# One of 32 adjacency chunks in each block multiplied unsplit in fp32, and the first skip rows loaded earlier

### Which function is being tuned?

```python
x = x + gnn(layernorm(x), adj)      # x: 8192 x 128, adj: 8192 x 8192, all fp32
x = x + ffn(layernorm(x))
# gnn(X, A): s = sigmoid(w)[:, None]; s * relu((A @ X) @ W_agg) + (1 - s) * X
# ffn: H = gelu(x @ W1 + b1), 512 wide; probs = softmax(H @ Wg + bg) over 8 experts;
#      out = probs[e] * (H @ Wd[e] + bd[e]) of the expert e with the largest prob
```

### What was edited?

Chunk 7 of blocks 1 to 15 is neither copied nor subtracted. TensorE multiplies it in fp32 from the raw ring with the two tiles xk, which GpSimd writes once, in block 0, ahead of its tiles of the fourth group. The split rings are counted by split chunks, and chunk 7's raw buffer is released by TensorE. The rows of x for the skip of block 0 are loaded ahead of chunk 32, where they were loaded behind chunk 34. The table's scratch `cmp` moves into memory that is free by then.

```diff
+FULL = 7
+def splits(t):
+    return sum(1 for i in range(CHUNKS, t) if i % CHUNKS != FULL)
+SPLIT = [t for t in range(CHUNKS, TICKS) if t % CHUNKS != FULL]
...
+        xk = sb("xk", [P, JB, C])
-        cmp = sb("cmp", [1, ETM, E])
...
# SyncE
-                if old >= CHUNKS:
-                    sp.wait_ge(adj_lo, old - CHUNKS + 1)
+                elif old >= CHUNKS and old % CHUNKS == FULL:
+                    sp.wait_ge(adj_mm, old + 1)
+                elif old >= CHUNKS:
+                    sp.wait_ge(adj_lo, splits(old + 1))
...
+            last = max(n for n in range(UNITS) if n % XB == 0)
+            sp.wait_ge(su_xn, (last + 1) * 2)
+            sp.wait_ge(su_xn_pool, (last + 1) * 2)
+            nc.sync.dma_start(xb[:, 0], x[:, 0]).then_inc(xs_in, 16)
             for t in range(CHUNKS, END):
                 if t < TICKS:
                     load(t)
-                if t == CHUNKS + CPU:
-                    sp.wait_ge(su_xn, UNITS * 2)
-                    sp.wait_ge(su_xn_pool, UNITS * 2)
-                    nc.sync.dma_start(xb[:, 0], x[:, 0]).then_inc(xs_in, 16)
...
# GpSimd, block 0
+                if n == FULL // CPU:
+                    for i in range(JB):
+                        k = FULL * JB + i - t0
+                        nc.gpsimd.tensor_scalar(xk[:, i, :], x_set[n % XB][:, k, :], mv1[:, t0 + k, 0:1],
+                                                rs1[:, t0 + k:t0 + k + 1], ALU.subtract, ALU.mult).then_inc(xk_done, 1)
...
# ScalarE
             def split(t):
+                if t % CHUNKS == FULL:
+                    return
+                n = splits(t)
                 act.wait_ge(raw_in[t % RAW], 16 * (t // RAW + 1))
-                if t >= CHUNKS + RING:
-                    act.wait_ge(adj_mm, t - RING + 1)
-                nc.scalar.activation(a_hi[:, t % RING], raw[:, t % RAW], ACT.Copy).then_inc(adj_hi, 1)
+                if n >= RING:
+                    act.wait_ge(adj_mm, SPLIT[n - RING] + 1)
+                nc.scalar.activation(a_hi[:, n % RING], raw[:, t % RAW], ACT.Copy).then_inc(adj_hi, 1)
...
# VectorE
             def split(t):
-                dve.wait_ge(adj_hi, t - CHUNKS + 1)
-                nc.vector.tensor_tensor(a_lo[:, t % RING], raw[:, t % RAW], a_hi[:, t % RING].bitcast(F32),
+                if t % CHUNKS == FULL:
+                    return
+                n = splits(t)
+                dve.wait_ge(adj_hi, n + 1)
+                nc.vector.tensor_tensor(a_lo[:, n % RING], raw[:, t % RAW], a_hi[:, n % RING].bitcast(F32),
                                         ALU.subtract).then_inc(adj_lo, 1)
...
# TensorE
+                if c == FULL:
+                    pe.wait_ge(xk_done, JB)
+                    pe.wait_ge(raw_in[t % RAW], 16 * (t // RAW + 1))
+                    for q in range(JB):
+                        mm = nc.tensor.matmul(agg[B % 2][:], xk[:, q, :], raw[:, t % RAW, q, :], start=False, stop=False)
+                    mm.then_inc(adj_mm, 1)
+                    return
+                i = splits(t)
+                pe.wait_ge(adj_lo, i + 1)
```

More of the change, by code:

```diff
@@ L228, in build @@
         assert o + GT * C <= RAW * JB * BLOCK
+        o += GT * C
+        cmp = [spare[0:1, GT * REC:GT * REC + ET[0] * E].rearrange("p (t e) -> p t e", e=E),
+               raw_flat[0:1, o:o + ET[1] * E].rearrange("p (t e) -> p t e", e=E)]
+        assert o + ET[1] * E <= RAW * JB * BLOCK
         h_t = [h_f[:, h, :] for h in range(HC - 1)] + [agg_t]
@@ L254, in build @@
         su_hi = sem("su_hi")
+        xk_done = sem("xk_done")
         su_lo = sem("su_lo")
@@ L368, in _ @@
                         if g >= TAIL_G:
-                            sp.wait_ge(adj_lo, TICKS - CHUNKS)
+                            sp.wait_ge(adj_lo, splits(TICKS))
                         old = earlier(R_SLOT, g)
@@ L627, in tile_table @@
                 tv = tvec[:, 0:n]
-                c3 = cmp[:, 0:n, :]
+                c3 = cmp[q]
                 def over_t(v):
@@ L765, in products @@
                 B, c = divmod(t, CHUNKS)
-                pe.wait_ge(adj_lo, t - CHUNKS + 1)
                 if c == 0 and B >= 2:
                     pe.wait_ge(agg_out, B - 1)
+                if c == FULL:
[7 more added lines that the diff above has]
+                pe.wait_ge(adj_lo, i + 1)
                 for q in range(JB):
@@ L771, in products @@
                     for n, (wt, a) in enumerate(((xw_hi, a_hi), (xw_hi, a_lo), (xw_lo, a_hi))):
-                        mm = nc.tensor.matmul(agg[B % 2][:], wt[:, j, :], a[:, t % RING, q, :],
+                        mm = nc.tensor.matmul(agg[B % 2][:], wt[:, j, :], a[:, i % RING, q, :],
                                               start=(j == 0 and n == 0), stop=(j == TILES - 1 and n == 2))
```

### What does the profiler show before the change?

The page is one execution under the profiler, slowest core; times in us unless marked ns, Lnnn a source line. Parts: engine busy times, 40 slices in busy tenths (PEclk is TensorE's granted clock), DMA queues, the critical chain, the costliest instruction groups (busy, mean ns, idle before and its releaser), DMA issues.

```text
span 1037.1 us, 14914 instructions
## 1 busy us (share of the span) xinstructions
PE 988.3 (95%) x4704; PEld 761.7 (73%) x4704; DVE 778.4 (75%) x1375; ACT 677.7 (65%) x856; POOL 296.8 (29%) x278
## 2 busy tenths in 40 slices
PE   5979999999999999999999998999999999998996
PEld 2438777777777777777777775778887778787996
DVE  4748787878788888888888878786976978555443
ACT  1237868686868677777777774876767686644442
POOL 7951030403030302121121202051410404055565
PEclk9999999999999999999999999999999999999999
DMA  9999989898989897979898988998897989452520
GB/s 357 362 341 355 353 292 366 297 371 290 380 276 391 262 403 265 405 260 397 272 373 283 362 283 320 348 338 302 274 352 251 346 323 350 161 147 93 147 73 25
DMA packets 100382, 307.15 MB, mean 296 GB/s; under 512 B 14113, under 2 KB 26788, under 8 KB 100306
## 3 DMA queue, kind: packets, MB, share of 16 engines
q1 hardware_dynamic: 92160, 289.84, 77.9%
q0 software_dynamic: 6560, 16.08, 4.2%
q10 hardware_dynamic: 1586, 0.29, 0.2%
HBM read 290.87 MB, written 16.33 MB: 296 GB/s over the span
## 4 chain that ended last, share of the span: by engine, by line
PE 75%; DVE 15%; DMA 4%; ACT 2%; issue 2%; ACTq 1%; DVEq 0%; POOL 0%; SPq 0%; POOLq 0%
PE agg L772 50%; PE hb L803 9%; DVE a_lo L556 9%; PE yb L883 6%; PE agg L783 4%; DMA raw<-in_adj 3%; ACT a_hi L472 2%; PE hb L838 2%; PE tb L816 1%; PE tb L793 1%; PE lb L847 1%; DVE st L682 1%; DMA rows_i<-in_rowid 1%; DMA xb<-in_x 1%; DVE rec L678 1%
## 5 line engine op out<-in xcount | busy, mean ns | idle before, releaser
L556 DVE TENSOR_TENSOR a_lo<-raw,a_hi 128x1024 fp32r<-128x1024 f32 x480 | 578.7, 1220 | 145.7 <-ACT a_hi L472 143.5
L472 ACT ACTIVATE a_hi<-raw 128x1024 fp32r<-128x1024 f32 x480 | 505.8, 1060 | 186.2 <-PE agg L772 113.1
L772 PE MATMUL agg<-a_hi,xw_hi 128*128 128x512 f32 x960 | 393.2, 410 | 24.9 <-DVE a_lo L556 24.7
L772 PE MATMUL agg<-a_lo,xw_hi 128*128 128x512 f32 x960 | 379.6, 395 | 0.0
L772 PE MATMUL agg<-a_hi,xw_lo 128*128 128x512 f32 x960 | 379.3, 395 | 0.0
L772 PEld LDWEIGHTS agg<-a_hi,xw_hi 128*128 128x128 f32 x960 | 180.7, 188 | 96.1 <-DVE a_lo L556 48.5
L772 PEld LDWEIGHTS agg<-a_hi,xw_lo 128*128 128x128 f32 x960 | 180.6, 188 | 44.2
L772 PEld LDWEIGHTS agg<-a_lo,xw_hi 128*128 128x128 f32 x960 | 180.9, 188 | 36.6 <-issue 0.2
L431 POOL TENSOR_TENSOR veps<-mv,eps 128x4 f32<-128x4 f32 x16 | 16.4, 1025 | 611.2 <-DVE mv L687 611.2
L446 POOL DMA_INDIRECT records<-rec,pos_b x64 | 114.1, 1783 | 24.5 <-issue 17.4
L548 ACT ACTIVATE eh<-hb,b1c 128x512 f32<-128x512 f32 x80 | 54.4, 687 | 54.7 <-PE hb L803 33.3
(11 more groups left out here) (129 smaller groups left out, 704.9 us busy)
## 6 DMA issues: line engine op xcount, KB each, us to landing
raw<-in_adj SPq DMA_DIRECT2D x512, 512.0 KB, 5.3
xb<-in_x SPq DMA_DIRECT2D x22, 256.0 KB, 6.5
recs<-records SPq DMA_DIRECT2D x40, 132.0 KB, 4.2
raw<-records SPq DMA_DIRECT2D x40, 132.0 KB, 2.4
recs<-in_x SPq DMA_DIRECT2D x10, 256.0 KB, 6.0
records<-zrec SPq DMA_DIRECT2D x16, 132.0 KB, 2.6
wd<-in_Wd POOLq DMA_DIRECT2D x4, 512.0 KB, 12.9
records<-rec,pos_b POOLq DMA_INDIRECT x64
```

Of the source, the lines that this page charges most:

```text
L472: nc.scalar.activation(a_hi[:, t % RING], raw[:, t % RAW], ACT.Copy).then_inc(adj_hi, 1)
L556: nc.vector.tensor_tensor(a_lo[:, t % RING], raw[:, t % RAW], a_hi[:, t % RING].bitcast(F32), ALU.subtract).then_inc(adj_lo, 1)
L772: mm = nc.tensor.matmul(agg[B % 2][:], wt[:, j, :], a[:, t % RING, q, :], start=(j == 0 and n == 0), stop=(j == TILES - 1 and n == 2))
```

### How fast was the old version?

| | before |
|---|---|
| median of 3 | 1040.2 us |
| profiled execution, its own time | 1038.92 us |
| its span in the profile | 1037.1 us |
| TensorE busy | 988.3 us (95%) |
| VectorE busy | 778.4 us (75%) |
| ScalarE busy | 677.7 us (65%) |
| a_lo subtraction, L556 | 480 times, 1220 ns each, 578.7 us |
| a_hi copy, L472 | 480 times, 1060 ns each, 505.8 us |
| TensorE waiting for a_lo | 24.7 us in 32 waits, the longest 6.9 us |
| DMA | 307.15 MB, mean 296 GB/s |

### Did it help?

Change in run time: -0.42%.

The changed kernel took 1034.67 us, the median of five runs (1033.88 to 1036.43), and the kernel before 1039.77 us in five (1037.82 to 1040.35). The ratio is 0.9958 with a 95% interval of 0.9943 to 0.9973, so about 4.4 us less, where about 10 us less were forecast.

A forecast was written before the change was run, and what follows sets the result against it. TensorE was taken to pace most of a full block, VectorE's subtraction the stretch right after a block's change. 1040.2 - 9.7 + 1.8 - 2 gave about 1030 us, with a range of 1021 to 1038 us.

The forecast's parts named there:

- TensorE's price: Chunk 7 in fp32 on TensorE: 1.72 us against 1.40 us for two matmuls, +0.32 us a chunk, +4.8 us in 15 blocks.
- The recovered waits: TensorE's waits for VectorE's subtraction in 15 blocks: 14.5 of 17.8 us recovered, net -9.7 us with the fp32 cost.
- The loss to late loads: Part of the 17.8 us of waits not recovered, where a load is late: 3.3 us.
- The rival: Chunk 7's later buffer release holds the in-order load queue, taking all VectorE gained: 1044.8 us; slower by over 0.2%: 0.09.
- Block 0, +1.8 us: In block 0 GpSimd's two more tiles, about 1.87 us, delay TensorE by nearly the whole pair: +1.8 us.
- The early skip load, -2 us: At block 1's start it takes the 6.9 us gap from ScalarE's path; with DMA engines full, only -2 us.

### Why the prediction had the direction right and the size wrong

**The outcome and its main cause.** The kernel became 4.4 us faster (ratio 0.9958, 0.9943 to 0.9973) where 10.2 us were forecast. The fp32 chunk takes one subtraction from VectorE where VectorE paces the block, and each block from 2 to 11 gains 1.0 us by its chunk 8. From chunk 12 to chunk 20 some 0.65 us of that are lost again (13.12 us where it was 12.47 us, mean of blocks 3 to 8), because the raw buffer of chunk 7 is now released by TensorE. So the load of chunk 13, with the in-order queue behind it, is issued 1.1 us later in its block, and chunk 17 lands about as late in the block as before (24.0 and 24.3 us) though TensorE wants it 1.0 us earlier. With the fp32 chunk in a buffer of its own, so that nothing of the ring waits for TensorE, the kernel took 1027.2 us; with that buffer and one wait that holds chunk 13's load until TensorE has multiplied chunk 7 it took 1034.1 us. The changed kernel itself took 1034.7 us. The wait moves that load from 9.2 to 12.9 us behind the block's start; the place that it had before the change, 11.8 us, was not tried with the shortened block, so how much of the loss is due to these last 1.1 us alone is not shown.

**TensorE's price.** The prediction put the fp32 form at +0.32 us a chunk, 4.8 us in 15 blocks. Right where TensorE paces: in blocks 13 and 15 of the trace the stretch to chunk 8 is longer by 0.31 us, and in block 13 nothing else changes. In blocks 2 to 11, which VectorE paces, it comes out of TensorE's wait for the subtraction of chunk 9, which is there before and after the change, so the block is no longer for it. The Trainium skill, "FP8 and Floating Point Precision", TensorE Precision Notes, has a true fp32 matmul as four passes through the array. These traces agree roughly: 0.86 us for an fp32 matmul against 0.233 us for each of the three fp32r ones that it replaces, 3.7 times.

**The recovered waits: the step that failed.** The prediction took TensorE's waits for VectorE's subtraction as the gain, 17.8 us, near 1.2 us in each of 15 blocks. It counted 14.5 us of them as recovered, which keeps 3.3 us aside for late loads, and set the price of 4.8 us against it, for -9.7 us. In the traces the same stretch, from chunk 6 of block 1 to the last chunk, became 4.6 us shorter (-6.3 us up to block 15 and +1.7 us in block 15). Two terms were mis-sized.

- The gain at its source, with the price in it, is 17.8 - 4.8 = 13.0 us in the prediction. Measured up to chunk 8 of each block it is 10.3 us: 10.6 us in blocks 2 to 14, and 0.3 us lost in block 15. The waits don't lie evenly over the blocks. Five of them, 4.0 us, stand in block 11, where VectorE builds a table between its subtractions, and they are as long after the change; blocks 13 and 15 have none, and only the price is paid there.
- The loss to late loads is 3.3 us in the prediction. Behind chunk 8 (in block 1 behind chunk 6) blocks 1 to 15 lose 5.7 us together. With chunk 7 in its own buffer blocks 2 to 14 lose nothing there, and the stretch from chunk 6 of block 1 to block 15 is 13.2 us shorter than before (758.9 to 745.7 us) and not 6.3 us. The late release put back into that kernel costs 6.9 us by the times.

Together they make the difference: 10.3 - 5.7 = 4.6 us.

**The rival.** The prediction named this mechanism, the later release of chunk 7's buffer holding the load queue, as the way to a slower kernel at 1044.8 us, there taking all of VectorE's gain. It acts, but takes about half, 5.7 of 10.3 us. And in blocks 3 to 8 it acts only when the block is shortened: with every chunk split and the late release alone, they took 53.11 us as before (53.13 us), though chunk 13 was loaded 1.7 us later: the longer block could bear it. That kernel still took 0.32% more (0.15 to 0.49%). In its trace 1.6 us of that lie in block 15; where the rest comes from is not shown.

**Block 0, +1.8 us.** The prediction had the two tiles that GpSimd makes more delay TensorE by 1.8 us. Measured are 1.36 us of standing still in the third group, and 1.3 us at the first chunk of block 1. The four kernels with the fp32 chunk began block 1 between 1.3 and 2.3 us later, the others up to 0.4 us later, so cause and size were right within what the traces vary.

**The early skip load, -2 us.** The prediction counted only 2 us of the 6.9 us for which TensorE stood still at the start of block 1, as the DMA engines were full there. Measured -2.4 us in block 1, and -2.2 us in the trace of the kernel with this load alone. The gap of 6.9 us was not all to be had: TensorE stood still later instead, with the DMA share at 1.03 and 413 GB/s. The Trainium skill, "DMA: Bandwidth & Descriptors", Bandwidth, has 425 GB/s measured for 16 MB from HBM to SBUF; the trace's 413 GB/s in a full stretch come near it, so full engines were rightly taken as a bound there. By the times the load alone is worth 0.07% (0.22% faster to 0.07% slower), too little to be told from nothing.

**Block 15.** It is 1.7 us longer than before, 1.4 us of it behind chunk 8, which stand in the 5.7 us above. It is 1.6 to 2.3 us longer in every kernel in which chunk 7's buffer is released late in that block, also with all chunks split (1.6 us), and not in the two in which it isn't. There chunk 27 is loaded behind record loads of the expert groups in the same queue, 42.6 us behind the block's start and not 40.3 us, and lands at 46.0 us and not at 44.8 us. ScalarE's list has the copy of chunk 27 ahead of an activation of the expert groups, and TensorE waits for that:

```profile
884.76 0.67 ACT L573 ACTIVATE eh<-hb,b1c 128x512 f32<-128x512 f32 x1
...
885.48 0.50 PE L840 MATMUL hb<-xnt_hi,w_hi 128*128 128x512 f32 x1 [0.99 <-ACT eh L573]
```

In the kernel before TensorE has no wait there. Why those record loads come later was not tried.

### What carries over to other kernels?

When an operand is read by another, later engine, ask which buffer that holds and who stands behind it: in an in-order load queue one late release moves every load after it. A wait taken from one engine is a gain only as far as the loads can follow the shorter block, and slack that hides a late release before the change is gone after it. Price both together: the late release alone cost nothing in the blocks that lost 0.65 us by it once they were shorter. And before a sum of waits is divided by the number of blocks, read in which blocks they stand.

### What did the runs show of the hardware that was not expected?

- One wait in the load queue, 3.7 us for one of 32 chunks of 512 KB (chunk 13 issued 12.9 and not 9.2 us behind the block's start), cost 0.7 us a block in the mean of blocks 3 to 8 (52.88 against 52.16 us; 0.1 to 1.7 us in single blocks), although chunks 8 to 12 had been loaded ahead.
- DMA engines that stood empty for about two or three microseconds in each of blocks 3 to 8 cost nothing by that: with an own buffer and every chunk split they were empty for two and a block took 53.10 us, as before. With the fp32 chunk two (52.79 us a block) and three empty microseconds (52.88 us) cost the same, as the loads started again at the same place, 12.9 us behind the block's start.
- An fp32 matmul among fp32r ones costs what it costs in a run of its own kind: 0.31 us more for the chunk in the blocks that TensorE paces, where the pace of block 0 gave 0.32 us.
